# One order of TensorE's stages against another, and the PSUM banks that go with it

## What was changed

TensorE's turn becomes keys, next t, gate, next v, channel mix, next scores, attention. Next t is written to banks 2 and 5, where next v goes after it (v now waits for t_lo), and the gate to banks 0 and 1, where the keys were. ScalarE makes t_hi ahead of the gate's tanh and of the next normalisation. VectorE's statistics are cut in two: the sums stay ahead of t_lo and the deviations come behind it.

```diff
--- before.py
+++ after.py
@@ -36,8 +36,10 @@
 
 
     KEY_BANK = (0, 1)
-    GATE_BANK = (2, 5)
-    T_BANK = (0, 1)
+
+    T_BANK = (2, 5)
+    FIRST_T_BANK = (0, 1)
+    GATE_BANK = (0, 1)
     V_BANK = (2, 5)
 
     XT_BANK = (3, 4)
@@ -124,6 +126,9 @@
 
         def attn_tile(b, i):
             return psum[:, LAST_ATTN_BANK[i], 0:D] if b == B - 1 else tile_of(ATTN_BANK, i)
+
+        def t_bank(b, d):
+            return T_BANK[d] if b > 0 else FIRST_T_BANK[d]
 
         def prob_bank(b, g):
             return LAST_PROB_BANK[g] if b == B - 1 else PROB_BANK[g]
@@ -293,11 +298,16 @@
 
             def project_t(b):
                 pe.wait_ge(x_lo_ready, 2 * b + 2)
-                if b > 0:
-
-                    pe.wait_ge(relu_ready, 2 * b)
                 for d in range(NC):
-                    three_passes(psum[:, T_BANK[d], :], [
+                    if b > 0 and d == 0:
+
+                        pe.wait_ge(exp_ready, 4 * b)
+                    elif b > 0:
+
+                        pe.wait_ge(v_lo_ready, 2 * b)
+                        if b > 1:
+                            pe.wait_ge(pT_lo_ready, 3 * b - 3)
+                    three_passes(psum[:, t_bank(b, d), :], [
                         (halves(w_hi["m"], w_lo["m"], c, slice(d * P, (d + 1) * P)), halves(x_hi, x_lo, c, slice(0, S)))
                         for c in range(NC)]).then_inc(t_ready, 1)
 
@@ -305,7 +315,7 @@
                 for i in range(NT):
                     if i % 2 == 0 and b > 0:
 
-                        pe.wait_ge(tanh_ready, 2 * b - 1 + i // 2)
+                        pe.wait_ge(t_lo_ready, 2 * b + 1 + i // 2)
                     last = three_passes(tile_of(V_BANK, i), [
                         (halves(x_hi, x_lo, c, slice(i * P, (i + 1) * P)), halves(w_hi["v"], w_lo["v"], c, slice(0, D)))
                         for c in range(NC)])
@@ -364,7 +374,10 @@
 
             def scores(b):
                 pe.wait_ge(t_lo_ready, 2 * b + 2)
-                for i in SCORE_ORDER:
+                for n, i in enumerate(SCORE_ORDER):
+                    if b > 0 and n < 2:
+
+                        pe.wait_ge(tanh_ready, 2 * b - 1 + n)
                     if i == 1:
 
                         pe.wait_ge(v_lo_ready, 2 * b + 1)
@@ -408,14 +421,9 @@
                     pe.wait_ge(w_lo_ready, W_AT["r"])
                 pe.wait_ge(mixr_lo_ready, b + 1)
                 for i in range(NT):
-                    if i == 0:
-
-                        pe.wait_ge(exp_ready, 4 * b + 4)
-                    elif i == 2:
-
-                        pe.wait_ge(v_lo_ready, 2 * b + 2)
-                        if b > 0:
-                            pe.wait_ge(pT_lo_ready, 3 * b)
+                    if i % 2 == 0:
+
+                        pe.wait_ge(relu_ready, 2 * b + 1 + i // 2)
                     last = three_passes(tile_of(GATE_BANK, i), [
                         (halves(mixr_hi, mixr_lo, c, slice(i * P, (i + 1) * P)), halves(w_hi["r"], w_lo["r"], c, slice(0, D)))
                         for c in range(NC)])
@@ -445,6 +453,9 @@
                 pe.wait_ge(pT_lo_ready, 3 * b + 3)
 
                 pe.wait_ge(v_lo_ready, 2 * b + 2)
+                if b == B - 1:
+
+                    pe.wait_ge(tanh_ready, 2 * B)
                 for n, i in enumerate(ATTN_ORDER):
                     last = three_passes(attn_tile(b, i), [
                         ((pT_hi[:, PROB_AT[i] + j * P:PROB_AT[i] + (j + 1) * P], pT_lo[:, PROB_AT[i] + j * P:PROB_AT[i] + (j + 1) * P]),
@@ -459,9 +470,10 @@
                 keys(b)
                 if not following:
                     transpose_probs(b)
+                if following:
+                    project_t(b + 1)
                 gates(b)
                 if following:
-                    project_t(b + 1)
                     project_v(b + 1)
                 channel_mix(b)
                 if following:
@@ -518,8 +530,8 @@
             def upper_t(b, chunks=range(NC)):
                 for d in chunks:
                     sc.wait_ge(t_ready, 2 * b + d + 1)
-                    nc.scalar.activation(t_first[:, d, :], psum[:, T_BANK[d], 0:P], ACT.Copy)
-                    nc.scalar.activation(t_hi[:, d, :], psum[:, T_BANK[d], :], ACT.Copy).then_inc(t_hi_ready, 1)
+                    nc.scalar.activation(t_first[:, d, :], psum[:, t_bank(b, d), 0:P], ACT.Copy)
+                    nc.scalar.activation(t_hi[:, d, :], psum[:, t_bank(b, d), :], ACT.Copy).then_inc(t_hi_ready, 1)
 
             def upper_v(b, halves=range(2)):
                 for h in halves:
@@ -584,7 +596,9 @@
                 for o in range(NC):
                     sc.wait_ge(relu_ready, 2 * b + o + 1)
                     nc.scalar.activation(act_hi[:, o, :], relu[:, o, :], ACT.Square).then_inc(act_hi_ready, 1)
-                if not following:
+                if following:
+                    upper_t(b + 1)
+                else:
                     upper_probs(b)
                 if b > 1:
                     sc.wait_ge(y_ready, 2 * b - 2)
@@ -594,7 +608,6 @@
                 if b + 2 < B:
                     normalise(b + 2)
                 if following:
-                    upper_t(b + 1)
                     upper_v(b + 1)
                     upper_mix(b + 1, mixk, mixk_hi, mixk_ready, mixk_hi_ready, key_ready)
                     upper_mix(b + 1, mixr, mixr_hi, mixr_ready, mixr_hi_ready, gate_ready)
@@ -604,13 +617,15 @@
 
         @block.vector
         def _(dv):
-            def statistics(b):
+            def sums(b):
                 for t in range(NT):
                     if b == 0:
                         dv.wait_ge(x0_loaded[t // 2], 16)
                     elif t == 0:
                         dv.wait_ge(x_loaded[b], 16)
                     nc.vector.bn_stats(stats[:, t, :], x_all[:, b % SLOTS, t, :]).then_inc(stats_ready, 1)
+
+            def deviations(b):
                 dv.wait_ge(stats_ready, 4 * b + 4)
                 if b > 0:
 
@@ -621,6 +636,10 @@
                 nc.vector.tensor_scalar(neg_mean[:, :], mv[:, :, 0], -1.0, None, ALU.mult)
                 nc.vector.tensor_scalar(var_eps[:, :], mv[:, :, 1], EPS, None, ALU.add).then_inc(var_ready, 1)
 
+            def statistics(b):
+                sums(b)
+                deviations(b)
+
             def transpose_squares(b):
                 dv.wait_ge(squares_moved, 16 * NB * (b - BY_SQUARES + 1))
 
@@ -650,7 +669,7 @@
             def lower_t(b, chunks=range(NC)):
                 for d in chunks:
                     dv.wait_ge(t_hi_ready, 2 * b + d + 1)
-                    nc.vector.tensor_tensor(t_lo[:, d, :], psum[:, T_BANK[d], :], f32(t_hi[:, d, :]),
+                    nc.vector.tensor_tensor(t_lo[:, d, :], psum[:, t_bank(b, d), :], f32(t_hi[:, d, :]),
                                             ALU.subtract).then_inc(t_lo_ready, 1)
 
             def lower_v(b):
@@ -750,8 +769,10 @@
                     for c in range(NC):
                         mix(b + 1, c)
                     if b + 3 < B:
-                        statistics(b + 3)
+                        sums(b + 3)
                     lower_t(b + 1)
+                    if b + 3 < B:
+                        deviations(b + 3)
                     lower_v(b + 1)
                     transpose_prob_squares(b)
                 else:
```

## What the kernel has to compute

```python
xn = _layernorm(x, axis=-1)
x = x + _L0_attn_ref(xn, Wk, bk, Wq, bq, Wv, bv) + _L0_ffn_ref(xn, W_r, W_k, W_v, mu_r, mu_k)
# attention:   k, q, v = xn @ W.T + b;  softmax(causal(q @ k.T * 256 ** -0.5)) @ v
# channel mix: xr = mu_r * xn + (1 - mu_r) * previous row;  xk likewise with mu_k
#              sigmoid(xr @ W_r.T) * (square(relu(xk @ W_k.T)) @ W_v.T)
```

## The kernel as it stood

| | before |
|---|---|
| median of the timed runs | 365.17 us (365.0 to 365.96) |
| the profiled execution's own time | 365.48 us |
| its span | 363.7 us |
| TensorE busy (weight loads apart) | 358.5 us, 99% |
| VectorE busy | 318.7 us, 88% |
| ScalarE busy | 270.3 us, 74% |
| GpSimd busy | 210.0 us, 58% |
| chain that ended last, by engine | PE 98%, DVE 1% |
| granted TensorE clock | 9 tenths or more in every slice |

### Profiler output for the unedited kernel

One profiled execution on the slowest core, in us unless ns is written; L12 is line 12 of the kernel. 1 busy time (PEld: TensorE's weight loads), 2 busy tenths in 40 slices (PEclk: granted clock), 3 DMA queues, 4 the chain that ended last, 5 costly groups with the idle time before them and its releaser, 6 DMA issues.

```text
span 363.7 us, 7106 instructions
## 1 busy us (share of the span) xinstructions
PE 358.5 (99%) x2446; PEld 334.6 (92%) x2446; DVE 318.7 (88%) x673; ACT 270.3 (74%) x608; POOL 210.0 (58%) x174
## 2 busy tenths in 40 slices
PE   8899999999999999999999999999999999999996
PEld 7798999999899999989999998999999999999996
DVE  4798989899998989999898999889899898687855
ACT  5799788695977959697795968779596877958650
POOL 5065738285673829568283855828486482647551
PEclk9999999999999999999999999999999999999999
DMA  7506655475754747475555747556572744636003
GB/s 274 188 3 144 172 135 174 153 182 152 168 173 112 194 146 188 128 192 152 140 167 165 190 115 184 152 150 172 171 182 66 167 132 117 179 118 132 0 2 115
DMA packets 130291, 53.15 MB, mean 146 GB/s; under 512 B 108618, under 2 KB 126544, under 8 KB 130256
## 3 DMA queue, kind: packets, MB, share of 16 engines
q1 hardware_dynamic: 129552, 52.18, 52.5%
q10 hardware_dynamic: 544, 0.52, 0.4%
q0 software_dynamic: 160, 0.01, 0.0%
HBM read 27.14 MB, written 25.56 MB: 145 GB/s over the span
## 4 chain that ended last, share of the span: by engine, by line
PE 98%; DVE 1%; DVEq 0%; issue 0%; POOL 0%; POOLq 0%
PE psum L275 31%; PE psum L277 31%; PE psum L276 31%; PE psum L325 2%; PE psum L378 2%; PE psum L290 1%; DVE x_lo L633 0%; PE psum L318 0%; PE psum L402 0%; PE psum L345 0%; DVE raw_w L678 0%; DVE w_lo_m L664 0%; DVE w_lo_kf L664 0%; DVE x_all L731 0%; DVEq L58 0%
## 5 line engine op out<-in xcount | busy, mean ns | idle before, releaser
L837 POOL TENSOR_TENSOR x_all<-x_all,gate 128x512 f32<-128x512 f32 x30 | 38.7, 1313 | 94.8 <-DVE x_all L731 94.8
L564 ACT ACTIVATE probs<-psum,neg_max 128x512 f32<-128x512 f32 (+1 forms) x64 | 33.4, 526 | 37.4 <-DVE neg_max L713 37.4
L819 POOL TENSOR_TENSOR mixk_lo<-mixk,mixk_hi 128x1024 fp32r<-128x1024 f32 x16 | 38.7, 2418 | 24.4 <-ACT mixk_hi L516 24.4
L275 PE MATMUL psum<-v_hi,pT_hi 128*128 128x256 f32 x160 | 46.5, 290 | 0.0
L276 PE MATMUL psum<-v_lo,pT_hi 128*128 128x256 f32 x160 | 45.2, 283 | 0.0
L277 PE MATMUL psum<-v_hi,pT_lo 128*128 128x256 f32 x160 | 45.2, 283 | 0.0
L852 POOL TENSOR_TENSOR act_lo<-act,act_hi 128x512 fp32r<-128x512 f32 x31 | 39.6, 1306 | 0.0
L819 POOL TENSOR_TENSOR mixr_lo<-mixr,mixr_hi 128x1024 fp32r<-128x1024 f32 x16 | 38.3, 2395 | 1.0 <-ACT mixr_hi L516 1.0
L848 POOL TENSOR_TENSOR act<-relu 128x512 f32<-128x512 f32 x32 | 32.8, 1047 | 6.1 <-ACT relu L571 6.1
L275 PE MATMUL psum<-w_hi_vf,act_hi 128*128 128x256 f32 x128 | 36.3, 283 | 0.0
L277 PE MATMUL psum<-w_hi_vf,act_lo 128*128 128x256 f32 x128 | 36.2, 283 | 0.0
(11 more groups left out here) (117 smaller groups left out, 1265.0 us busy)
## 6 DMA issues: line engine op xcount, KB each, us to landing
prob_rows<-probs SPq DMA_DIRECT2D x15, 640.0 KB, 2.9
raw_w<-prob_rows SPq DMA_DIRECT2D x60, 160.0 KB, 3.6
x_all<-in_L_attn_x SPq DMA_DIRECT2D x15, 512.0 KB, 4.3
out<-x_all SPq DMA_DIRECT2D x15, 512.0 KB, 3.5
xn_rows<-xn SPq DMA_DIRECT2D x14, 512.0 KB, 2.6
raw_qk<-xn_rows SPq DMA_DIRECT2D x56, 128.0 KB, 3.0
x_all<-in_L_attn_x SPq DMA_DIRECT2D x2, 256.0 KB, 3.8
out<-x_all SPq DMA_DIRECT2D x4, 128.0 KB, 1.7
```

What stands on the lines that cost most here:

```text
L275: nc.tensor.matmul(dst, s_hi, m_hi, start=(n == 0), stop=False)
L564: nc.scalar.activation(probs[:, PROB_AT[i]:PROB_AT[i] + (i + 1) * P], score_tile(i, (i + 1) * P), ACT.Exp, bias=neg_max[:, i:i + 1], accum ...
L819: nc.gpsimd.tensor_tensor(lo[:, :, :], whole[:, :, :], f32(hi[:, :, :]), ALU.subtract).then_inc(lo_ready, 1)
L837: nc.gpsimd.tensor_tensor(x_all[:, b % SLOTS, two, :], x_all[:, b % SLOTS, two, :], gate[b % 2][:, two, :], ALU.add).then_inc(y_ready, 1)
```

## Measured

Run time went up by 1.6%.

The kernel after the change took 371.39 us (370.96 to 371.85, 5 runs), beside 365.88 us for the kernel before on the same chip (365.0 to 366.48). The ratio is 1.0155, with a 95% interval of 1.0141 to 1.0169: it is slower, by 5.5 us.

What follows compares the result with a forecast made beforehand. TensorE was taken to bound the kernel, so reordering could only add waits: 13 iterations x 0.33 us of v's wait for t_lo = 4.3 us, giving 369.5 us. It predicted 369.3 us, between 365.4 and 372.3.

Steps and rivals of the forecast that it cites:

- TensorE bounds the kernel, and the new order removes nothing from its work: TensorE has no gap mid-span, 21.39 us an iteration; the same matmuls reordered can only add a wait or slightly change the ends.
- v comes 0.3 to 0.4 us late in 13 iterations, 4.3 us in all: Next v, wanting to start at 184.72, waits for the first t_lo and starts at 185.0 to 185.1; 13 x 0.33 us.
- the sum: The forecast's total: 13 iterations with sums x 0.33 us = 4.3 us of added wait, giving 369.5 us.
- an estimated 0.1 to 0.2 us for the semaphore and the first weights: Between the first t_lo's end at about 184.9 and v's start, an allowance putting v at 185.0 to 185.1.
- The lateness comes back in every turn, since VectorE follows TensorE nearly without pause: VectorE's next turn starts from the scores, so v's lateness is a loop, repeated in each of 13 iterations with sums.
- Iteration 0 counted like the others: No separate term for the first iteration; the wait was taken as 0.33 us in each of 13 iterations with sums.
- Next t's slack of 0.36 us to x_lo just does: Next t moves up to 179.06, x_lo is done at 178.70; should just do, otherwise adds a microsecond or two.
- The later tanh and normalisation only use slack of ScalarE: ScalarE's tanh and normalisation, moved later by the change, were claimed to use only its slack; no time was added.

## Afterwards

### Why the prediction was right or wrong

The kernel became slower for the reason that was forecast. The main cause is the wait of next v for t_lo, new because v is written to the banks in which t lies: VectorE comes to t_lo only behind its four sums, TensorE loses 0.31 us in each of 11 iterations (21.70 us in place of 21.39) and more in iteration 0. With the four sums moved behind t_lo and nothing else touched, the kernel took 367.82 us in place of 371.39, and the loss went from 1.55% to 0.71%. With only one sum of 0.33 us moved it took 368.62 us, with v on time in almost every iteration (21.43 us each); in the profiled executions the stretch from the first keys to the last was as short as with all four moved, 323.55 against 323.52 us. With the deviations put back ahead of t_lo, v stopped for 2.36 us and the kernel took 404.09 us.

Point by point:

- **TensorE bounds the kernel, and the new order removes nothing from its work.** Right. The last two full iterations, which have no statistics, take 21.42 to 21.43 us in the new order. That is not quite the 21.39 of the old order: from its first matmul to the next stage, t takes 2.81 us in place of 2.795, and v 2.88 in place of 2.865. The forecast had no term for it; the cause was not looked into. Over the kernel it is 0.5 us.
- **v comes 0.3 to 0.4 us late in 13 iterations, 4.3 us in all.** Right in cause, and close in size for the regular iteration: 0.31 us, where the sum had 0.33. Of that 0.17 us is waiting (v started 0.29 us behind the last matmul of the gate where 0.12 is usual), 0.1 us is the stop itself (the next matmul came 0.22 us behind v's first, not 0.12) and 0.035 us is what the new order costs without any wait. So v itself came less late than forecast. The forecast had put an estimated 0.1 to 0.2 us for the semaphore and the first weights ahead of v; v started some 0.1 us behind the end of t_lo, at about 188.1, and another 0.1 us was lost right behind v's first matmul. With that, and the 0.035 us that no term stood for, it is partly luck that 0.31 comes so near to 0.33. It was 11 such iterations, 3.4 us; iterations 0 and 10, the other two with sums, cost more.
- **The lateness comes back in every turn, since VectorE follows TensorE nearly without pause.** Right in what it gives, not quite in the path. The sums start 10.29 us behind the start of attention in both kernels, but on the way VectorE stands 0.83 us waiting for ScalarE's upper half of the normalised rows, so ScalarE is part of that loop.
- **Iteration 0 counted like the others.** This was the term that was most under-sized: it cost 1.58 us, not 0.33. There VectorE does the whole statistics of one sequence and the sums of another ahead of t_lo, so v came 0.8 us late. And x_lo, the lower half of the normalised rows that t is made of, ended at 29.64 us, about 0.6 us after t could have started (0.23 us behind the start of the keys' last matmul at 28.85). With the sums moved behind t_lo the wait of v was gone, that for x_lo stayed, and the iteration cost 0.64 us.
- **Next t's slack of 0.36 us to x_lo just does.** Right in 13 of 15 iterations. It failed in iteration 0 (0.62 us late) and, by 0.06 us, in iteration 10.
- **The later tanh and normalisation only use slack of ScalarE.** This step failed; the sum had nothing for it. ScalarE had the time, but the normalised rows have a way to go: written to memory, read back rearranged, transposed by VectorE, and from there to x_lo and next t. Begun some 2.3 us later (12.85 us behind the start of attention, not 10.51), that DMA came up to 1 us late in single iterations. It took 0.36 us of the 0.67 us of iteration 10, and 1.3 us in two iterations once the sums were out of the way. With the sums moved and the normalisation put back ahead of the tanh as well, the kernel took 366.6 us, 0.26% over the kernel before (interval 0.12 to 0.40%).

The forecast of 369.3 us was 2.1 us short of the 371.39. Of that, 0.7 us is that the kernel before took 365.88 us beside the changed one and not 365.17, and 1.25 us is iteration 0. The loss itself was forecast at 4.1 us and came to 5.5 us.

What stays open is the 0.035 us an iteration, and whether iteration 0 can be freed of its wait for x_lo; neither was tried. Even with both orders mended, no kernel with the new turn had a median as low as the old one's.

### What to carry to other kernels

When a stage moves into the banks of another, ask what the engine that empties them has in its queue ahead of that, and compare to the moment at which the next writer wants to start. Where that engine's turn itself starts from the bound engine's last result, a lateness of a few tenths of a microsecond comes back in every iteration. Here that was a threshold: moving just that much work behind the emptying was enough. Follow what an off-path engine makes through its DMA too before you call its delay free. And when matmuls overlap, read the distance between their starts and the waits of the weight loads, since the busy share said 21.99 of 22.00 us while 0.3 us an iteration were being lost.

### What the runs showed of the hardware

Two VectorE operations of four elements a lane, the last of the deviations, took 0.17 and 0.16 us with GpSimd idle, and 0.67 and 1.31 us where they met GpSimd's act_lo, ending with its operations (the second at 84.40, GpSimd's at 84.37). Both are from the kernel with the deviations put back ahead of t_lo; for the idle case, its iteration 0:

```profile
31.40 0.17 DVE L636 TENSOR_SCALAR neg_mean<-mv 128x4 f32<-128x4 f32 x1
31.48 0.16 DVE L637 TENSOR_SCALAR var_eps<-mv 128x4 f32<-128x4 f32 x1
```

GpSimd's next operation started at 31.72. In iteration 8 of that kernel the second one slipped in between two of GpSimd's and took 0.16 us, and that iteration was 22.89 us, not 24.03. The Trainium skill, SBUF — State Buffer, "Who interferes with whom", says that tensor_scalar can run in a mode that takes the port shared with GpSimd, and that whoever issues first holds it for its whole instruction. The trace agrees: the length follows what is left of GpSimd's operation. Nearly all of the fall of VectorE's busy time, from 318.7 to 307.9 us, is in these two operations: the 16 instances of the second small operation took 15.5 us before the change and 2.5 us after it, those of the first 8.8 and 11.1 us.

A stop of TensorE cost about 0.1 us beyond the wait: the matmul behind it came 0.22 us after it, not 0.12. With a stop of 2.36 us in an iteration of 24, the granted clock fell to the lower level (0.50 of full speed) behind the stop in 4 of the 11 such iterations, which cost about 1.5 us each; the stops of up to 0.95 us of the changed kernel left it at 1.00.
